# Causal attention and routed output as one loop over blocks, with the output product in three fp32r passes

## The diff under test

`routed_output` is gone as a stage; its work is in the loop of `causal_attention`, two blocks behind on TensorE and ScalarE, three on VectorE. The output weights are split into a high and a low fp32r part on GpSimd during the stage before, the attended values by a save on ScalarE (high) and a subtraction on VectorE (low). Each product is three fp32r passes. Both halves of a block's experts go to the same bank, one after the other, around the values of a later block. The division by the row sum moves from the probabilities to the routing weights.

```diff
@@ -2071,21 +2070,36 @@
+        @block.gpsimd
+        def _(pool):
+            pool.wait_ge(m.ffn_loaded, 32)
+            m.pool.on(pool)(nc.gpsimd.tensor_copy(m.f.op_high[:, :], ffn_columns(m, "op")))
+            nc.gpsimd.tensor_tensor(m.f.op_low[:, :], ffn_columns(m, "op"), m.f.op_high[:, :], ALU.subtract)
...
+    f.op_high, f.op_low = take("op_high", E * D, F32R), take("op_low", E * D, F32R)
+    f.a_high, f.a_low = take("attended_high", 2 * P, F32R), take("attended_low", 2 * P, F32R)
+    f.by_expert = take("by_expert", 5 * SUP)
...
     scale = float(D) ** -0.5
     score = lambda n: m.bank[n % 2]
     turn = m.bank[2]
-    out = lambda n: m.bank[3][:, (n % 2) * SUP:(n % 2) * SUP + P]
+    out = m.bank[3][:, 0:P]
+    Y = m.bank[3][:, SUP:2 * SUP]
+    by_expert = Y.rearrange("p (e c) -> p e c", e=HALF)
...
             def turns(n):
                 b, i = divmod(n, QB)
-                pe.wait_ge(z.normed, n + 1)
+                pe.wait_ge(z.exped, n + 1)
                 for h, (a, c) in enumerate(halves_of((i + 1) * P)):
...
             def values(n):
                 b, i = divmod(n, QB)
                 pe.wait_ge(z.copied, copies[n + 1])
-                if n >= 2:
-                    pe.wait_ge(z.saved, n - 1)
+                after(pe, z.saved, 2 * n)
                 for kb in range(i + 1):
-                    mm = nc.tensor.matmul(out(n), m.vS[:, (b * QB + kb) * P:(b * QB + kb + 1) * P],
+                    mm = nc.tensor.matmul(out, m.vS[:, (b * QB + kb) * P:(b * QB + kb + 1) * P],
                                           pT[:, n % 2, kb * P:(kb + 1) * P], start=(kb == 0), stop=(kb == i))
                 mm.then_inc(z.summed, 1)
+            def product(n, half):
+
+                pe.wait_ge(z.saved, 2 * n + 2)
+                if half:
+                    pe.wait_ge(o.scaled, n + 1)
+                else:
+                    after(pe, o.taken, n)
+                cut = slice(half * SUP, (half + 1) * SUP)
+                three_passes(m, Y, a_high[:, n % 2], a_low[:, n % 2], m.f.op_high[:, cut], m.f.op_low[:, cut], True,
+                             True).then_inc(o.product, 1)
+
...
             scores(0)
             scores(1)
-            for n in range(NBLK):
+            for n in range(NBLK + 2):
                 if n + 2 < NBLK:
                     scores(n + 2)
-                turns(n)
-                if n:
+                if n < NBLK:
+                    turns(n)
+                if n >= 2:
+                    product(n - 2, 0)
+                if 1 <= n <= NBLK:
                     values(n - 1)
-            values(NBLK - 1)
+                if n >= 2:
+                    product(n - 2, 1)
+            norm.on_tensor(pe, turn=output)
...
+            def weigh(n):
+
+                dve.wait_ge(z.exped, n + 1)
+                step(nc.vector.reciprocal(rl[:, n:n + 1], l[:, n:n + 1]))
+                nc.vector.tensor_scalar(rw[:, n, :], m.rw[:, n, :], rl[:, n:n + 1], None, ALU.mult).then_inc(z.weighed, 1)
+            def low(n):
+
+                dve.wait_ge(z.saved, 2 * n + 1)
+                nc.vector.tensor_tensor(a_low[:, n % 2], out, a_high[:, n % 2], ALU.subtract).then_inc(z.saved, 1)
+
+            def take(n):
+
+                dve.wait_ge(o.product, 2 * n + 2)
+                dve.wait_ge(o.scaled, n + 1)
+                dve.wait_ge(z.weighed, n + 1)
+                for e in range(HALF):
+                    ins = nc.vector.scalar_tensor_tensor(out=taken[:, n % 2, e, :], in0=by_expert[:, e, :],
+                                                         scalar=rw[:, n, HALF + e:HALF + e + 1],
+                                                         in1=scaled[:, n % 2, e, :], op0=ALU.mult, op1=ALU.add)
+                ins.then_inc(o.taken, 1)
...
             top(0)
-            for n in range(NBLK):
-                w = (n % QB + 1) * P
+            for n in range(NBLK + 3):
+                if 2 <= n < NBLK + 2:
+                    low(n - 2)
+                if n >= 3:
+                    take(n - 3)
                 if n + 1 < NBLK:
                     top(n + 1)
-                dve.wait_ge(z.exped, n + 1)
-                step(nc.vector.reciprocal(rl[:, n % 2:n % 2 + 1], l[:, n % 2:n % 2 + 1]))
-                nc.vector.tensor_scalar(p[:, n % 2, 0:w], p[:, n % 2, 0:w], rl[:, n % 2:n % 2 + 1], None,
-                                        ALU.mult).then_inc(z.normed, 1)
+                if n < NBLK:
+                    weigh(n)
+                if n >= 4:
+                    finish(n - 4)
+                if n >= 3:
+                    fold(n - 3)
+            finish(NBLK - 1)
+            norm.on_vector(dve)
...
             def save(n):
                 act.wait_ge(z.summed, n + 1)
-                nc.scalar.activation(m.aC[:, n * P:(n + 1) * P], out(n), ACT.Copy).then_inc(z.saved, 1)
+                after(act, o.product, 2 * (n - 1))
+                nc.scalar.activation(a_high[:, n % 2], out, ACT.Copy).then_inc(z.saved, 1)
+
+            def scale_half(n):
+
+                act.wait_ge(o.product, 2 * n + 1)
+                act.wait_ge(z.weighed, n + 1)
+                after(act, o.taken, n - 1)
+                for e in range(HALF):
+                    ins = nc.scalar.activation(scaled[:, n % 2, e, :], by_expert[:, e, :], ACT.Copy, scale=rw[:, n, e:e + 1])
+                ins.then_inc(o.scaled, 1)
             exps(0)
-            for n in range(NBLK):
+            for n in range(NBLK + 2):
                 if n + 1 < NBLK:
                     exps(n + 1)
-                copy(n)
-                if n:
+                if n < NBLK:
+                    copy(n)
+                if n >= 2:
+                    scale_half(n - 2)
+                if 1 <= n <= NBLK:
                     save(n - 1)
-            save(NBLK - 1)
...
-
-def routed_output(m, tmp, norm):
-
...
-            for k in range(NBLK):
-                for i in range(2):
-                    after(pe, (z.scaled, z.taken)[i], k - 1)
-                    nc.tensor.matmul(m.bank[2 + k % 2][:, i * SUP:(i + 1) * SUP], m.aC[:, k * P:(k + 1) * P],
-                                     ffn_columns(m, "op")[:, i * SUP:(i + 1) * SUP], start=True,
-                                     stop=True).then_inc(z.product, 1)
...
```

More of the change, by code:

```diff
@@ L1860, in feed_forward_tiles @@
     end, at = at, start
-    f.a = take("ffn_a", N)
-    at = start
     f.mlp_parts = [take(name, MLP_BUFFERS * SUP, F32R) for name in ("scaled_high", "scaled_low")]
@@ L1886, in feed_forward @@
     tmp = m.ffn[:, 0:FFN_COLS["op"][0]]
-    m.aC = f.a
-    causal_attention(m, tmp)
-    m.nC = f.n2
     m.rw = turned[:, 3 * N:3 * N + NBLK * E].rearrange("p (k e) -> p k e", e=E)
     m.sums = turned[:, 2 * N:3 * N].rearrange("p (k c) -> p k c", k=NBLK)
-    routed_output(m, tmp, LayerNorm(m, m.hC, m.nC, m.a("ln2w"), m.a("ln2b"), tmp=0, high=f.n_high, arena=turned))
+    m.nC = f.n2
+    causal_attention(m, tmp, LayerNorm(m, m.hC, m.nC, m.a("ln2w"), m.a("ln2b"), tmp=0, high=f.n_high, arena=turned))
     gating = SimilarityGating(m, m.nC, m.sims[:, TILE:2 * TILE], m.rowg[:, E:2 * E], tmp)
@@ L2072, in _, with causal_attention @@
             copy_v(NSUP - 1)
-def causal_attention(m, tmp):
+        @block.gpsimd
[3 more added lines that the diff above has]
+            nc.gpsimd.tensor_tensor(m.f.op_low[:, :], ffn_columns(m, "op"), m.f.op_high[:, :], ALU.subtract)
+def causal_attention(m, tmp, norm):
     nc = m.nc
-    names = ("scored", "maxed", "negmax", "exped", "normed", "turned", "copied", "summed", "saved")
+    names = ("scored", "maxed", "negmax", "exped", "weighed", "turned", "copied", "summed", "saved")
     z = semaphores(m.sem, "ca_", names)
+    o = semaphores(m.sem, "ro_", ("product", "scaled", "taken", "folded"))
     p = tmp[:, 0:2 * T].rearrange("p (u k) -> p u k", u=2)
     pT = tmp[:, 2 * T:4 * T].rearrange("p (u k) -> p u k", u=2)
-    col = tmp[:, 4 * T:4 * T + 8]
-    mx, nm, l, rl = (col[:, 2 * i:2 * i + 2] for i in range(4))
+    col = tmp[:, 4 * T:4 * T + 4 + 2 * NBLK]
+    mx, nm, l, rl = col[:, 0:2], col[:, 2:4], col[:, 4:4 + NBLK], col[:, 4 + NBLK:4 + 2 * NBLK]
+    rw = tmp[:, 4 * T + 64:4 * T + 64 + NBLK * E].rearrange("p (k e) -> p k e", e=E)
+    a_high, a_low = (v.rearrange("p (u c) -> p u c", u=2) for v in (m.f.a_high, m.f.a_low))
+    HALF = E // 2
+    scaled, taken, folded = (m.f.by_expert[:, a * SUP:c * SUP] for a, c in ((0, 2), (2, 4), (4, 5)))
+    scaled, taken = (v.rearrange("p (u e c) -> p u e c", u=2, e=HALF) for v in (scaled, taken))
+    folded = folded.rearrange("p (u e c) -> p u e c", u=2, e=2)
     scale = float(D) ** -0.5
@@ L2109, in turns @@
                 b, i = divmod(n, QB)
-                pe.wait_ge(z.normed, n + 1)
+                pe.wait_ge(z.exped, n + 1)
                 for h, (a, c) in enumerate(halves_of((i + 1) * P)):
                     if n:
-                        last = copies[n] if h == 0 or copies[n] - copies[n - 1] == 2 else copies[n]
```

(54 more changed lines are left out.)

## What the kernel has to compute

```python
rw = _gating(n1.reshape(b * t, c), smha_sim, smha_gates, MIN_ATT).reshape(b, t, -1)      # 8 experts
q = jnp.einsum('btc,ech,bte->bth', n1, q_proj, rw)                                        # k, v alike
scores = jnp.einsum('bth,bsh->bts', q, k) * scale
scores = jnp.where(causal, scores, -jnp.inf)
attn = jnp.einsum('bts,bsh->bth', jax.nn.softmax(scores, axis=-1), v)
attn_out = jnp.einsum('bth,ehc,bte->btc', attn, o_proj, rw)
hs = x + attn_out
n2 = _layernorm(hs, ln2_w, ln2_b)
```

## Baseline

| | |
|---|---|
| median of 3 runs | 542.56 us |
| the profiled execution | 543.28 us |
| span of its slowest core (core 5) | 541.3 us |
| span of the other cores | 535.9 to 539.9 us |
| TensorE busy, whole span | 469.5 us (87%) |
| VectorE busy, whole span | 419.1 us (77%) |
| ScalarE busy, whole span | 372.0 us (69%) |
| TensorE busy from 302.00 to 308.00 (attention) | 5.74 us |
| TensorE busy from 308.00 to 314.00 (attention) | 6.00 us |
| TensorE busy from 326.00 to 332.00 (routed output) | 6.00 us |
| granted clock in these three stretches | 1.00 |
| first score product | 299.90 us |
| last value products (318.90 + 3.51) end | 322.41 us |
| output products begin, end | 323.03, 337.00 us |
| first statistics of the layer norm | 339.34 us |

### Profiler output for the unedited kernel

How to read it: one execution, slowest core, us unless ns; L and a number is a source line. 1 busy time by engine, 2 the same in 40 slices (tenths; PEclk the granted TensorE clock), 3 DMA queues, 4 the chain that set the end, 5 groups by cost and what they waited for, 6 DMA issues and landing times. The chain is left out here.

```text
span 541.3 us, 10495 instructions; the slowest of 8 cores (535.9 to 541.3 us)
## 1 busy us (share of the span) xinstructions
PE 469.5 (87%) x3627; PEld 297.3 (55%) x3627; DVE 419.1 (77%) x916; ACT 372.0 (69%) x690; POOL 239.2 (44%) x376
## 2 busy tenths in 40 slices
PE   2807899999999998998899899899789678887897
PEld 2502344444444443545788575577565567776686
DVE  3699789999999897467786639667689799995533
ACT  3851688888899897776532557587378499993652
POOL 4248677676667788730000000004103498972300
PEclk9965899999999999999999999899999999999999
DMA  5046744753340000300000000000170000000000
GB/s 152 10 136 184 249 143 116 211 151 91 98 111 1 4 1 2 118 2 2 0 1 0 2 0 2 0 1 1 59 297 2 0 1 1 1 2 1 0 1 10
DMA packets 9732, 29.29 MB, mean 54 GB/s; under 512 B 2512, under 2 KB 3536, under 8 KB 9296
## 3 DMA queue, kind: packets, MB, share of 16 engines
q1 hardware_dynamic: 7948, 26.20, 16.1%
q10 hardware_dynamic: 1348, 1.90, 1.2%
q0 software_dynamic: 384, 0.53, 0.4%
HBM read 23.38 MB, written 5.24 MB: 53 GB/s over the span
## 5 line engine op out<-in xcount | busy, mean ns | idle before, releaser
L1210 DVE CUSTOM_DVE_ANT_0 attention_arena<-bank,attention_arena 128x1024 f32<-128x1024 f32 x128 | 150.3, 1223 | 12.5 <-PE bank L1060 10.4
L1237 ACT ACTIVATE attention_arena<-bank 128x512 f32<-128x512 f32 x256 | 139.2, 594 | 29.2 <-issue 12.3
L983 POOL TENSOR_TENSOR attention_arena<-attention_arena 128x256 f32<-128x256 f32 x128 | 78.3, 626 | 36.4 <-DVE attention_arena L1210 34.7
L1134 PE MATMUL bank<-attention_arena 128*32 128x256 f32 x1024 | 82.2, 393 | 0.3
L2292 POOL TENSOR_TENSOR scaled_low<-ffn_tile,scaled_high 128x512 fp32r<-128x512 f32 x8 | 10.3, 1293 | 137.7 <-ACT scaled_high L2356 137.7
L115 PE MATMUL bank<-ident 128*128 128x128 f32 x488 | 61.7, 276 | 0.1
L115 PEld LDWEIGHTS bank<-ident 128*128 128x128 f32 x488 | 58.3, 192 | 3.8 <-issue 2.9
L2810 POOL TENSOR_TENSOR mixer_arena<-mixer_arena 128x1536 f32<-128x1536 f32 x15 | 51.6, 3445 | 5.1 <-ACT mixer_arena L2738 5.1
L1134 PEld LDWEIGHTS bank<-attention_arena 128*32 128x32 f32 x1024 | 20.2, 108 | 38.3 <-ACT attention_arena L1237 27.1
L1060 PE MATMUL bank<-attention_arena 64*128 64x512 bf16 x128 | 27.4, 425 | 15.5 <-DMA attention_arena<-k_parts 11.8
L1109 PE MATMUL bank<-attention_arena 51*128 51x256 bf16 x384 | 38.1, 276 | 1.3 <-POOL attention_arena L1006 0.6
(11 more groups left out here) (421 smaller groups left out, 997.1 us busy)
## 6 DMA issues: line engine op xcount, KB each, us to landing
late<-exp_w SPq DMA_DIRECT2D x1, 4694.5 KB, 16.3
ffn_tile<-ffn_w SPq DMA_DIRECT2D x2, 1536.0 KB, 8.3
attention_arena<-q_parts SPq DMA_DIRECT2D x16, 96.0 KB
ffn_tile<-q_parts SPq DMA_DIRECT2D x16, 96.0 KB
attention_arena<-before_folded SPq DMA_DIRECT2D x8, 144.0 KB
attention_arena<-q_folded SPq DMA_DIRECT2D x7, 144.0 KB
attention_arena<-after_folded SPq DMA_DIRECT2D x7, 144.0 KB
att_tile<-att_w SPq DMA_DIRECT2D x1, 908.0 KB, 8.0
```

Source lines behind the costliest of these rows:

```text
L983: nc.gpsimd.tensor_tensor(own(k), own(k), t.rowmax[:, k % 32:k % 32 + 1].broadcast_to([P, 2 * P]), ALU.subtract).then_inc(z.lowered, 1)
L1134: mm = nc.tensor.matmul(pv[32 * h:32 * (h + 1), :], t.vstat[g % 2][:, j, h, :], t.probsT[:, b % PROBS, h // 2, h % 2, :], start=(s == 0), ...
L1210: nc.vector.tensor_tensor_reduce(weighted(k), score[k % 2][:, :], t.decay[:, start:start + T], 1.0, NEG, ALU.mult, ALU.max, t.rowmax[:, k ...
L1237: nc.scalar.activation(t.probsT[:, b % PROBS, e].rearrange("p q t -> p (q t)"), tiles[tile_of(b, e) % 3], ACT.Exp).then_inc(z.emptied, 1)
```

## A guess before measuring

With one bank for both halves, an in-order chain of waits was to bound the merged loop and start the layer norm's statistics 11 us later: 542.6 + 11 = 553.6 us. Predicted 553.5 us, 8 in 10 between 548.5 and 557.5.

## Measured

The edit cost 2.2% of the run time.

The changed kernel took 555.6 us, and the ratio to the kernel before is 1.0224, 95% interval 1.0157 to 1.0291: slower, and whether by more than 2% is not decided. Executions in which the cores of a die ran at a lower clock (two of its four) are left out of every time and ratio, so its bare median of 576.4 us is not used.

The account below looks back on a forecast made before the run.

Parts of the forecast that it names:

- The chain: In the merged loop, product, take, maximum, exponential, copy and scaling run in order: 6.2 us a turn at 768 columns.
- TensorE sets the pace: In both stages TensorE is the limit, so the cheaper output products save about 3 us of its work.
- The other side that the prediction named: In the merged loop, maximum and copy run earlier, TensorE stays full, the stage ends 3 us earlier: about 540 us.
- The price of a product itself: In the output products, three passes at 0.22 us make about 0.68 us, against 0.87 us for an old product.
- The splitting on GpSimd costs nothing: Ahead of the attention, GpSimd's splitting of the output weights lies beside a stage that TensorE fills; no time added.
- Nothing behind changes: After the merged loop, from the layer norm's statistics on, the rest of the kernel was to stay unchanged.

## Afterwards

### Why the prediction of about 11 us more held, and which of its steps failed

**The measured outcome and its main cause.** The kernel became slower, ratio 1.0224 (1.0157 to 1.0291), 555.6 against 542.6 us. The main cause is a cycle through three engines in the merged loop. The take (VectorE's multiplying and adding of a block's last four experts) waits for that block's second product, and the row maximum of a later block is queued behind it on VectorE. The exponential waits for the maximum, and the scaling of the first four experts stands behind exponential and copy on ScalarE. The next second product waits for the scaling. Four turns of that cycle took 24.6 us. With nothing changed but the maximum ahead of the take they took 20.5, and the kernel 551.3 instead of 555.6 us. The second cause is the one bank for both halves. Where the last three blocks could use spare banks, the stretch lost 3.6 us and the kernel took 550.5 us. With both edits the stretch fell from 48.65 to 40.88 us, against 38.89 before the change, and the ratio from 1.0224 to 1.0061. Of the 9.8 us by which the stretch grew, 4.2 are the order of maximum and take, 3.6 the one bank in the last blocks, 0.9 a small subtraction ahead of the maximum, and 1.1 were not taken apart. The stretch is the work from the first row maximum of the attention to the first statistics of the layer norm.

**The chain.** The prediction listed the links of one turn, from second product over take, maximum, exponential, copy and scaling to the next second product, and gave 6.2 us for the turn with 768 columns, though the links as it sized them add up to 6.05. The trace has them in that order and 6.0 us. For the four turns it said 5.9, 6.2, 6.5, 6.9 and they were 5.6, 6.0, 6.3, 6.7. For the last three blocks it said 4.3, 4.6, 4.3 and they were 4.5, 4.7, 4.5. The stretch from the first maximum to the layer norm was to grow by 11.2 us and grew by 9.8 on six cores: the four turns began 1.0 us earlier than forecast (the last pass of the first second product started 7.94 us behind the first maximum, where 309.4 - 300.45 = 8.95 was forecast) and were 0.9 us shorter in sum, and the last three blocks were 0.5 us longer. The Trainium skill, on the page "PSUM — Partial Sum Buffer" in its section "Engine vs sequencer instructions", calls the queues of ScalarE and VectorE strict FIFO. The trace agrees: a maximum whose scores were ready at 310.50 us started at 315.83, at the end of the take ahead of it, which ran from 314.79 for 1.13 us.

**TensorE sets the pace.** The prediction held that TensorE limits both stages, so that the cheaper products by themselves would save 3 us of its work. This step was half right. The old output products filled TensorE at 1.71 us for a block, but VectorE had nearly as much to do. With the three passes alone, in the old two stages, the routed stage ran at 1.57 us for each block with VectorE never idle, and not at the 1.37 us of two faster products. The 3 us came to 0.9 us of the stretch, and to nothing in the time: ratio 1.0014 (0.9997 to 1.0031), as splitting the weights on GpSimd took 1.4 us ahead of it. The other side that the prediction named, a TensorE kept full in the merged loop and about 540 us, would have needed more than cheaper products. The price of a product itself held, 0.68 instead of 0.87 us. The Trainium skill, in "FP8 and Floating Point Precision" under "TensorE Precision Notes", counts four passes for true FP32; the old product of 0.87 us beside single passes of 0.22 to 0.23 us agrees.

**The splitting on GpSimd costs nothing.** The prediction let it lie beside a stage that TensorE fills and put it at nothing. This step failed. While GpSimd split the weights (1.04 and 2.40 us), two instructions of VectorE took 1.30 and 2.71 us instead of 0.43 and 0.69, TensorE waited 0.73 us for them, and the stage was 1.4 us longer on every core. It was so in the traces of this kernel and of the one with the passes alone in the old stages. No run left out the splitting alone, but in the 50 us ahead of the attention the changed kernel loses time at this place and at no other.

**"Nothing behind changes."** This step failed. On seven of eight cores the rest of the kernel took 1.4 to 2.0 us more than before. On core 1, where it was followed up, it was 1.89 us: 0.2 had come by 89 us behind the changed loop, 1.5 by 100 us, and 1.86 by the end of the selective scan. TensorE's granted clock fell from 1.00 to 0.50 there, 84 to 90 and again 94 to 100 us behind the loop. On two cores the clock fell inside the loop too, for 1.7 us more.

**The number was close partly by luck.** The slowest core grew by 553.7 - 541.3 = 12.4 us, where 11.2 were forecast. The loop itself took 1.4 us less than forecast and lost clock added 1.7 to it. The splitting added 1.4, and this core had come to it about 1 us earlier than the slowest one before. The rest added only 0.5, as the slowest core before had a loss of clock of its own there. That the forecast of 553.5 us lies so near the 555.6 measured comes from errors that nearly cancel.

**Left open.** Why the clock falls a second time in the scan, 94 to 100 us behind the loop, on all cores of this kernel and on none before is not settled: the instructions there are the same. Some 1.1 us of the stretch are left with all three edits (maximum ahead of the take, spare banks, maximum ahead of the small subtraction). With the third edit only the stretch is known (39.98 us), not the time. What the splitting would cost in another place was not tried.

### What to carry to other kernels

Before two stages are merged into one loop, write for every engine the order of its queue in one turn, and follow each wait to the instruction that ends it: where the path comes back to the same instruction of the next turn, its durations in sum are the least time of a turn, however idle the engines are. Put what feeds the longest chain (here the row maximum) ahead of anything that waits for another engine; in the old stages one subtraction of 0.29 us queued ahead of the maximum and the division cost 8.4 us. And before a faster product is counted as won, add up the busiest other engine for one block: 1.57 us of VectorE left 0.14 of the 0.34 us by which two products fell, from 1.71 to 1.37. Work given to an idle engine is not free by that either: compare how long the other engines' instructions beside it take, before and after.

### What the hardware showed that was not expected

GpSimd slowed VectorE, though neither waits for the other's result. Beside GpSimd's cast of 128x1024 elements a cast of 128x512 on VectorE took 1.30 instead of 0.43 us, and beside GpSimd's subtraction one of 128x512 on VectorE took 2.71 instead of 0.69 us. All eight cores show it, within 0.02 us.

TensorE lost its full clock after short waits. On core 6 of the changed kernel, from 330 to 333 us, it had been busy 0.82 of 3 us, with no wait over 2.2 us, at a granted clock of 1.00. After that the clock was 0.68 over 3 us, and passes of one product followed each other at 0.42 to 0.43 us (336.10 to 336.53) in place of 0.23. The same loop kept 1.00 throughout on core 5, with waits of the same length. The Trainium skill describes two levels of 1.2 and 2.4 GHz, set by how busy TensorE has been ("TensorE: Matmul & The Clock Gate", "What's actually happening"); 0.43 to 0.23 us is a factor of about 1.9, which agrees.

The loss can come far from the edit. The scan's instructions did not change, but 94 to 100 us behind the changed loop the clock was at half on all eight cores for some 3 us, and on none of the kernel before. With both edits it was so on four cores, whose rest took 202.2 to 202.4 us, while the three without any loss there took 200.4 to 200.5. So a kernel that trims or stretches one stage is judged by each core's other stages too, and not by that stage alone.
